# Layer 3 attention: one compact turn of P, K = 32 products per head and batch into four banks, q and k turned into banks of their own, another order

### What is the reference?

```python
h = _ln(x, ln1_g, ln1_b) + shift
qkv = (h @ Wqkv.T).reshape(b, n, 3, H, HD)
q = _ln(qkv[:, :, 0].transpose(0, 2, 1, 3), qn_g, qn_b)
k = _ln(qkv[:, :, 1].transpose(0, 2, 1, 3), kn_g, kn_b)
v = qkv[:, :, 2].transpose(0, 2, 1, 3)
scores = jnp.einsum('bhnd,bhmd->bhnm', q, k) / jnp.sqrt(jnp.float32(HD))
attn = jax.nn.softmax(scores, axis=-1)
o = jnp.einsum('bhnm,bhmd->bhnd', attn, v)
o = o.transpose(0, 2, 1, 3).reshape(b, n, H * HD)
x = x + o @ Wout.T
tok = x.reshape(-1, d)
gate = jax.nn.softmax(tok @ Wgate.T, axis=-1)
...
```

### What was edited?

- P is turned by one instruction over all 128 partitions into a compact tile (each 32 x 32 block in place), and no block-diagonal tile has to be zeroed.
- Weighted values are products of K = 32 (one sequence), M = 64, N = 32, four per head, 64 per tile, where there were 16 of K = 128, N = 128. Sequence b goes to bank 2 + b, so one round holds all heads. Two copies bring them to SBUF, two banks each.
- q is turned into banks 0 and 1, k into 2 and 3 (those of their own projections). Output goes to bank 4, the tail to bank 0.
- The order of the work of all three engines in a step is another, with the residual of tile t-1 last on VectorE.
- `keep_busy(n, b)`, n matmuls of zeros in bf16, 128x512, now stands in the last step and behind the loop, 29 in all.

```diff
@@ -114,8 +114,8 @@
...
         V3 = AR2[:, 5 * TOK:5 * TOK + 3 * W3].rearrange("p (b n) -> p b n", b=3)
-        PTB = sb("PTB", 2 * H3 * P)
-        PTB3 = PTB[:, :].rearrange("p (b h n) -> p b h n", b=2, h=H3)
+        PTB = sb("PTB", TOK + TOK // 2)
+        PT3 = PTB[:, 0:2 * H3 * N].rearrange("p (b u c n) -> p b u c n", b=2, u=2, c=C3)
         EX = sb("EX", 2 * 512)
@@ -124,7 +124,7 @@
...
         OA = sb("OA", TOK)
-        O3 = OA[:, :].rearrange("p (c n) -> p c n", c=C3)
+        O3 = OA[:, :].rearrange("p (b c n) -> p b c n", b=BT, c=C3)
         ST = sb("ST", 4 * 2 * H3)
@@ -303,7 +303,6 @@
...
                                         hmask[:, HA:NH].unsqueeze(2).broadcast_to([P, NH - HA, P]), ALU.mult).then_inc(sem("kbd_p"), 1)
-            nc.gpsimd.memset(PTB[:, :], 0.0).then_inc(sem("ptb_zero"), 1)
@@ -571,41 +570,44 @@
             def queries(t):
...
                 if t >= 1:
-                    pe.wait_ge(sem("q3n"), t)
+                    pe.wait_ge(sem("q3t"), 2 * t)
                 for i in range(2):
...
             def keys(t):
-                if t >= 1:
-                    pe.wait_ge(sem("k3n"), t)
+                if t >= 2:
+                    pe.wait_ge(sem("o3"), 2 * t - 3)
+                elif t == 1:
+                    pe.wait_ge(sem("k3t"), 2)
                 for i in range(2):
...
             def values3(t):
-                if t >= 1:
-                    pe.wait_ge(sem("k3t"), 2 * t)
+                if t >= 2:
+                    pe.wait_ge(sem("o3"), 2 * t - 2)
+                elif t == 1:
+                    pe.wait_ge(sem("v3s"), 1)
                 for i in range(2):
...
-            def turn(t, src, ready, n_ready, free, n_free, done):
...
-                pe.wait_ge(sem(ready), n_ready)
-                for k in range(2):
-                    pe.wait_ge(sem(free), n_free[k])
-                    for c in range(4 * k, 4 * k + 4):
-                        m = pe.transpose(PS[:, 4 + k, (c % 4) * P:(c % 4 + 1) * P], src[:, c * P:(c + 1) * P], ident)
-                    m.then_inc(sem(done), 1)
+            def turn(t, s, nm):
...
+                pe.wait_ge(sem(nm + "n"), t + 1)
+                if s == 0 and t >= 3:
+                    pe.wait_ge(sem("tail_read"), t - 2)
+                for c in range(C3):
+                    m = pe.transpose(PS[:, 2 * s + c // 4, (c % 4) * P:(c % 4 + 1) * P], QK3N[s][:, c * P:(c + 1) * P], ident)
+                    if c % 4 == 3:
+                        m.then_inc(sem(nm + "tp"), 1)
             def scores3(t):
...
                     pe.wait_ge(sem("hn"), 8)
-                if t >= 2:
-                    pe.wait_ge(sem("x3"), t - 1)
-                if t >= 3:
-                    pe.wait_ge(sem("tail_read"), t - 2)
+                if t >= 1:
+                    pe.wait_ge(sem("shifted3"), t)
                 for c in range(C3):
@@ -617,34 +619,33 @@
...
-            def av3(t, rnd):
-                if rnd == 0:
-                    pe.wait_ge(sem("pt3"), t + 1)
-                    if t + 1 < NT:
-                        pe.wait_ge(sem("shifted3"), t + 2)
-                    else:
-                        pe.wait_ge(sem("x3"), t)
-                        pe.wait_ge(sem("tail_read"), t - 1)
-                else:
-                    pe.wait_ge(sem("o3"), 2 * t + 1)
-                for c in range(4 * rnd, 4 * rnd + 4):
+            def av3(t):
+                pe.wait_ge(sem("pt3"), t + 1)
+                pe.wait_ge(sem("v3s"), min(t + 2, NT))
+                if t >= 1:
+                    pe.wait_ge(sem("x3"), t)
+                for c in range(C3):
                     for u in range(2):
-                        h = 2 * c + u
-                        m = mm(PS[64 * u:64 * u + 64, 6 + (c % 4) // 2, 256 + (c % 2) * P:256 + (c % 2 + 1) * P],
-                               V3[:, t % 3, h * HD3:(h + 1) * HD3], PTB3[:, t % 2, h, :], start=True, stop=True)
+                        for b in range(BT):
+                            r = slice(32 * b, 32 * b + 32)
+                            h = 2 * c + u
+                            m = mm(PS[64 * u:64 * u + 64, 2 + b, 32 * c:32 * c + 32], V3[r, t % 3, h * HD3:(h + 1) * HD3],
+                                   PT3[r, t % 2, u, c, :], start=True, stop=True)
                 m.then_inc(sem("av3"), 1)
             def out3(t):
                 pe.wait_ge(sem("o3"), 2 * t + 2)
+                pe.wait_ge(sem("v3s"), min(t + 3, NT))
                 for c in range(C3):
-                    m = mm(PS[:, 7, 256:256 + P], WO3[:, c * P:(c + 1) * P], O3[:, c, :], start=(c == 0), stop=(c == C3 - 1))
+                    m = mm(PS[:, 4, 0:P], WO3[:, c * P:(c + 1) * P], O3[:, :, c, :], start=(c == 0), stop=(c == C3 - 1))
                 m.then_inc(sem("out3"), 1)
             def tail(t):
                 pe.wait_ge(sem("x3"), t + 1)
-                mm(PS[:, 6, 256:256 + E], XA[:, t * P:(t + 1) * P], W3S[:, P + 4 * W3:P + 4 * W3 + E], start=True, stop=True)
-                pe.transpose(PS[:, 6, 384:512], XA[:, t * P:(t + 1) * P], ident).then_inc(sem("tail"), 1)
+                pe.wait_ge(sem("q3n"), min(t + 4, NT))
+                mm(PS[:, 0, 0:E], XA[:, t * P:(t + 1) * P], W3S[:, P + 4 * W3:P + 4 * W3 + E], start=True, stop=True)
+                pe.transpose(PS[:, 0, P:2 * P], XA[:, t * P:(t + 1) * P], ident).then_inc(sem("tail"), 1)
@@ -655,31 +656,35 @@
...
                 elif step == START3 + 3:
-                    turn(0, QK3N[0], "q3n", 1, "v3s", (1, 1), "q3tp")
+                    turn(0, 0, "q3")
                 elif step == START3 + 4:
-                    turn(0, QK3N[1], "k3n", 1, "q3t", (1, 2), "k3tp")
+                    turn(0, 1, "k3")
             queries(1)
-            for t in range(NT + 1):
-                if t < NT:
-                    scores3(t)
-                if t + 1 < NT:
-                    values3(t + 1)
-                    keys(t + 1)
+            for t in range(NT):
+                scores3(t)
                 if t >= 1:
-                    av3(t - 1, 0)
-                if t + 1 < NT:
-                    turn(t + 1, QK3N[0], "q3n", t + 2, "v3s", (t + 2, t + 2), "q3tp")
-                if t >= 1:
-                    av3(t - 1, 1)
-                    out3(t - 1)
-                if t + 1 < NT:
-                    turn(t + 1, QK3N[1], "k3n", t + 2, "q3t", (2 * t + 3, 2 * t + 4), "k3tp")
+                    av3(t - 1)
                 if t >= 2:
                     tail(t - 2)
-                if t + 2 < NT:
-                    queries(t + 2)
-            pe.wait_ge(sem("tail_read"), NT - 1)
+                if t + 1 < NT:
+                    keys(t + 1)
+                    turn(t + 1, 0, "q3")
+                    values3(t + 1)
+                    if t + 2 < NT:
+                        queries(t + 2)
+                    turn(t + 1, 1, "k3")
+                else:
+                    keep_busy(4, 1)
+                if t >= 1:
+                    out3(t - 1)
+            keep_busy(4, 1)
+            av3(NT - 1)
+            tail(NT - 2)
+            keep_busy(4, 1)
+            out3(NT - 1)
+            keep_busy(3, 1)
             tail(NT - 1)
+            keep_busy(14, 1)
...
             for t in range(NT):
@@ -935,19 +940,20 @@
             def turned3(t, s, g, b_, nm, ks=(0, 1)):
...
                     act.wait_ge(sem(nm + "p"), 2 * t + k + 1)
-                    A(QK3[:, t % 2, s, 4 * k:4 * k + 4, :].rearrange("p c n -> p (c n)"), bank(4 + k),
+                    A(QK3[:, t % 2, s, 4 * k:4 * k + 4, :].rearrange("p c n -> p (c n)"), bank(2 * s + k),
                       ACT.Identity, bias=vcol(b_), scale=vcol(g)).then_inc(sem(nm), 1)
             def exp3(t):
...
-            def out3(t, rnd):
-                act.wait_ge(sem("av3"), 2 * t + rnd + 1)
+            def out3(t):
+                act.wait_ge(sem("av3"), t + 1)
                 if t >= 1:
                     act.wait_ge(sem("out3"), t)
-                A(O3[:, 4 * rnd:4 * rnd + 4, :].rearrange("p (k c) n -> p k (c n)", k=2), PS[:, 6:8, 256:512],
-                  ACT.Identity).then_inc(sem("o3"), 1)
+                for k in range(2):
+                    A(O3[:, 2 * k:2 * k + 2, :, :].rearrange("p b c n -> p b (c n)"), PS[:, 2 + 2 * k:4 + 2 * k, 0:C3 * N],
+                      ACT.Identity).then_inc(sem("o3"), 1)
             def rs3(t, s, nm):
@@ -955,7 +961,7 @@
             def values3(t):
...
                 if t >= 3:
-                    act.wait_ge(sem("av3"), 2 * (t - 2))
+                    act.wait_ge(sem("av3"), t - 2)
                 A(V3[:, t % 3, :].rearrange("p (k n) -> p k n", k=2), PS[:, 4:6, :], ACT.Identity).then_inc(sem("v3s"), 1)
@@ -971,26 +977,23 @@
...
                     turned3(0, 1, "l3_kg", "l3_kb", "k3t")
-            for t in range(NT + 1):
-                if t + 1 < NT:
-                    square3(t + 1, 0, "q3")
-                    rs3(t + 1, 0, "q3")
-                if t < NT:
-                    exp3(t)
```

(71 more changed lines are left out.)

### What did one profiled run look like?

One profiled execution on the slowest core, in us unless ns is written; L12 is line 12 of the kernel. 1 busy time (PEld: TensorE's weight loads), 2 busy tenths in 40 slices (PEclk: granted clock), 3 DMA queues, 4 the chain that ended last, 5 costly groups with the idle time before them and its releaser, 6 DMA issues.

```text
span 380.3 us, 7066 instructions
## 1 busy us (share of the span) xinstructions
PE 268.7 (71%) x2920; PEld 163.5 (43%) x2920; DVE 234.6 (62%) x460; ACT 191.4 (50%) x352; POOL 73.0 (19%) x76
## 2 busy tenths in 40 slices
PE   8876976764673657797869988799895750028865
PEld 3444622221231323233435665565664640028865
DVE  0777994523554674515666787588788248885533
ACT  2679754267667725374646476365662124002630
POOL 6084620105405700000000000000001010024652
PEclk9989996967867666899969999999997775555999
DMA  8970140000000000000000000000000001001232
GB/s 277 430 308 2 48 178 2 0 0 0 0 2 0 3 0 3 0 0 0 2 2 2 2 2 9 9 3 9 10 0 11 7 14 55 1 7 29 29 75 58
DMA packets 7583, 15.07 MB, mean 40 GB/s; under 512 B 1280, under 2 KB 6272, under 8 KB 6912
## 3 DMA queue, kind: packets, MB, share of 16 engines
q1 hardware_dynamic: 6000, 13.24, 9.4%
q0 software_dynamic: 832, 0.79, 1.3%
q10 hardware_dynamic: 720, 0.61, 0.5%
HBM read 12.79 MB, written 1.84 MB: 38 GB/s over the span
## 4 chain that ended last, share of the span: by engine, by line
PE 34%; DVE 23%; issue 19%; ACT 11%; DMA 8%; POOL 3%; SPq 1%; POOLq 0%; DVEq 0%; ACTq 0%
DMA W3S<-in_w 4%; PE PS L640 4%; PE PS L633 3%; PE PS L576 3%; PE PS L599 3%; DVE ST L1242 3%; PE PS L427 3%; PE PS L616 3%; DMA out<-WK,IDX 3%; DVE PTB L1358 3%; PE PS L512 2%; PE PS L519 2%; ACT AR L823 2%; DVE AR L1249 2%; ACT OA L949 2%
## 5 line engine op out<-in xcount | busy, mean ns | idle before, releaser
L304 POOL TENSOR_TENSOR AR<-WK,CO 128x1280 f32<-128x1280 f32 x16 | 38.0, 2386 | 62.3 <-DVE WK L1180 36.2
L427 PE MATMUL PS<-AR,QT 128*32 128x512 f32 x128 | 21.7, 754 | 18.9 <-POOL AR L304 13.5
L313 POOL MEMSET AR<- 128x8 bf16 x8 | 1.0, 125 | 154.5 <-ACT AR L938 154.5
L816 ACT ACTIVATE AR<-WK,CO 128x128 f32<-128x128 f32 x96 | 29.5, 390 | 1.6 <-DVE WK L1180 1.5
L938 ACT ACTIVATE AR<-PS,V 128x512 f32<-128x512 f32 x32 | 23.9, 771 | 9.9 <-PE PS L599 9.8
L1249 DVE TENSOR_TENSOR AR<-PS,ST 128x1024 f32<-128x1024 f32 x16 | 19.6, 1225 | 11.4 <-ACT ST L788 11.4
L599 PE MATMUL PS<-CO,AR 128*128 128x128 f32 x128 | 18.2, 287 | 8.9 <-DVE AR L1249 6.5
L1283 DVE STREAM_TRANSPOSE PTB<-EX 32x512 f32<-32x512 f32 x32 | 22.4, 700 | 0.4
L1009 ACT ACTIVATE OA<-PS,V 128x128 f32<-128x128 f32 x8 | 3.7, 457 | 36.8 <-PE PS L723 36.8
L640 PE MATMUL PS<-OA,W3S 128*128 128x128 f32 x128 | 18.0, 298 | 5.6 <-ACT OA L949 5.6
L633 PE MATMUL PS<-PTB,AR 128*64 128x128 f32 x256 | 19.3, 297 | 3.5 <-DVE EX L1262 1.6
(11 more groups left out here) (282 smaller groups left out, 617.6 us busy)
## 6 DMA issues: line engine op xcount, KB each, us to landing
W3S<-in_w SPq DMA_DIRECT2D x1, 2116.0 KB, 16.2
W<-in_w SPq DMA_DIRECT2D x1, 2048.0 KB, 11.3
FC<-in_wm SPq DMA_DIRECT2D x1, 2048.0 KB, 19.8
W<-in_wm SPq DMA_DIRECT2D x1, 2048.0 KB, 7.4
W<-in_w SPq DMA_DIRECT2D x1, 1152.0 KB, 7.8
XA<-in_xT SPq DMA_DIRECT2D x1, 512.0 KB, 5.1
B<-in_b2s SPq DMA_DIRECT2D x1, 512.0 KB, 20.0
out<-PT SPq DMA_DIRECT2D x8, 64.0 KB, 1.5
```

Of the source, the lines that this page charges most:

```text
L304: nc.gpsimd.tensor_tensor(KBD[:, n % 2, HA:NH, :], SQ[:, c:c + P].unsqueeze(1).broadcast_to([P, NH - HA, P]), hmask[:, HA:NH].unsqueeze(2) ...
L427: m = mm(PS[32 * b:32 * b + 32, 4 + n % 2, :], QT[:, c + 32 * b:c + 32 * b + 32], KBD[:, n % 2, :, 32 * b:32 * b + 32], start=True, stop=True)
L816: m = A(KBD[:, n % 2, h, :], SQ[:, c:c + P], ACT.Identity, scale=hmask[:, h:h + 1])
```

### How long did it take before?

| what | value |
|---|---|
| median of 3 runs | 381.56 us (380.95 to 388.18) |
| profiled execution, its own time | 382.12 us |
| its span | 380.3 us |
| TensorE busy (PE) | 268.7 us, 71% |
| weight loads (PEld) | 163.5 us, 43% |
| VectorE busy (DVE) | 234.6 us, 62% |
| ScalarE busy (ACT) | 191.4 us, 50% |
| mean granted TensorE clock | 0.847 of full |

### Faster or slower?

Change in run time: +2.6%.

The kernel takes 393.02 us (median of 4 runs, 390.46 to 399.81) against 382.66 us before (4 runs): ratio 1.0264, 95% interval 1.0173 to 1.0354. The profiled execution took 393.38 us, its span is 391.6 us (380.3 before).

The account below looks back on a forecast made before the run. TensorE was taken to pace the loop, with a new circle binding each steady tile at 13.65 us. Savings of 3.3 (six tiles), 2.5 (first tile) and 5.5 us (end) sum to 11.3, less 1.2 charged: likeliest 371.5 us, 366 to 377.5.

Parts of the forecast that it names:

- The turn of P and the order: Steady loop: four P turns of 0.700 us become one of about 0.7; 0.55 us less a tile, 3.3 over six.
- the circle: Steady loop: weighted values, keys, turned q, queries(t+2), squares, scaling of q, residual, back to weighted values; 13.65 us a tile.
- The first tile: First of eight tiles, partly at half clock: 16.0 us before, 13.5 expected, 2.5 us less.
- The small products themselves: Weighted values in each tile: 128 small instructions take 1.4 us instead of 2.2, saving TensorE 0.8 us.
- The waits for instructions: Dense scores and weighted values: probable instruction fetch, seen once as a 2.44 us stall in the scores; 1.2 us charged.
- The clock: No clock loss charged in the middle tiles; at the end, a clock kept up was part of 5.5 us less.
- The end: Last scores to last residual: 18.3 us becomes about 12.8 by one turn, one round and a clock kept up; 5.5 less.
- The way to the other side: Loop stalls of 2.4 us in most tiles (seven more, 17 us) plus half-clock fillers: about 390 us; slower: 0.06.

### Why was the prediction wrong?

**The main cause.** The change makes the weighted values of a tile out of 64 products of K = 32 and N = 32, right behind the 64 small products of the scores, in place of 16 of K = 128. Each block alone ran 128 matmul and 128 weight-load instructions in 1.3 to 1.5 us, and where one packet of 256 instructions ended within them, the next came too late: TensorE stood 16.1 us in the loop with nothing that the profile names to wait for, each time until 2.2 to 2.6 us after an instruction packet had started, and behind these blocks its clock was at 1.2 GHz in six of eight tiles. With 16 large products put back and all else of the change kept (the laying of P for them left out), the kernel took 371.97 us in place of 393.02 (0.969 of the kernel before in place of 1.026), and the waiting fell to 2.8 us.

**The turn of P and the order: right.** The prediction gave a tile without a stall 13.65 us, by a circle through weighted values, queries, their squares, the scaling of q and the residual. The one such tile of the changed kernel takes 13.74 us (234.20 to 247.94), and with 16 large products 13.73 us; in both the weighted values do wait for the residual that closes the circle, for 0.72 and 0.62 us. The circle's other links were not tested one by one. The first tile was forecast at 13.5 us, measured 12.7 (16.0 before). For the loop 110.7 us follow from the forecast (122.0 less 11.3); with 16 large products it took 111.7 us. The turn of P went from four times 0.700 us to one of 0.702.

**The small products themselves: right.** 1.4 us a tile was taken for the block; unstalled and at full clock it takes 1.49 us (15.6 us for the eight blocks in all, most of them broken by stalls and partly at low clock). But that is the size that mattered least.

**The waits for instructions: the step that failed.** The prediction saw one wait of 2.44 us in the scores before, named instruction fetch as the probable reason, saw that the two dense blocks would now follow each other, and charged 1.2 us for the whole loop. TensorE waited 16.1 us (3.3 before, so 12.8 us more): seven times ahead of or within the weighted values and four times in the scores. The two marks that bind it to the instructions, 256 of them from stall to stall and a 16 KB packet of the instruction queue that starts 2.2 to 2.6 us before TensorE goes on, were only looked for afterwards, though the 2.44 us wait of the kernel before has the second of them too (packet at 243.90 us, next matmul at 246.28). One wait in eight tiles was read as a rare event; it was a cost that appears when a boundary falls into a dense stretch, and the change doubled that stretch. When the kernel before got its scores twice, it stalled in each of eight tiles and lost 37 us, some 10 us of them the second set's own work.

**The clock: a term that was missing.** The prediction counted on the same clock in the middle tiles, and on a better one at the end. The keys of the loop took 22.7 us of TensorE, against 13.9 us with 16 large products; the turns 17.7 against 15.0. That is 11.5 us, about as much as the 13.3 us of additional waiting. The two together, 24.8 us, are about the 23.0 us by which the two loops differ (134.7 and 111.7 us); besides, the output projection took 1.4 us more (17.2 against 15.8) and the weighted values themselves 2.1 us less (15.6 against 17.7). The low clock came with the stalls: in the changed kernel it fell in each of the six tiles that stood over 1 us, and with the output projection moved between the two blocks in the three tiles with a 2 us stall and in none of the four without. Whether small products can bring it down alone isn't settled: with half as many of them, of M = 128, it fell in a tile that shows no stall, in one execution of a kernel whose times spread from 382.5 to 398.2 us.

**The end: half right.** 12.8 us were forecast from the last scores to the last residual. It took 15.4 us (303.58 to 318.99; 18.3 before), with stalls of 1.9 us, and an output projection of 3.42 us at low clock where the fillers should have kept it up. With 16 large products it was 13.6 us. The fillers ahead of the gate cost nothing visible: the part behind the last residual became 1.5 us shorter.

**The way to the other side was the way it went.** A stall in most tiles was named with about 390 us, at a chance of 0.06. Its mechanism was right for the stalls (they came in six of the seven tiles with both blocks), it had no low clock in the loop, and its chance was far too low. The fillers at half clock ahead of the gate, that were part of it, did not come.

**What stays open.** That a crossing costs 2.4 us in one tile and 0.2 us in another follows from how much work TensorE still has when the packet starts; what decides when it starts does not show. It was between 0 and 211 instructions ahead of the crossing in the changed kernel. Putting 1.9 us of long matmuls between the two blocks left three stalls in the tiles that it touches and gave no time (392.4 us), so it is not a simple limit of blocks per time. That the wait is for instructions is concluded from the spacing, the packets and their times, and the response to the number of instructions; no record names it.

### What carries over to other kernels?

Count the instructions of a dense TensorE stretch beside its arithmetic: a form with fewer and larger products can win by far though its block takes longer (1.97 us against 1.49 us here, and 21 us less in all). A single wait of 2 us without a named reason inside a block of tiny products is a warning of what doubling that block will cost. And a stretch of tiny products that stalls can leave a low clock to the large ones behind it, so price both.

### What did the runs show of the hardware?

- Instructions between consecutive stalls in a dense stretch: 256, with packets of 16 KB on the instruction queue (23 packets with 16 large products, 25 with 32 small, 29 with 64 small, and 31 with the old kernel's scores made twice: one more for each 256 more instructions).
- TensorE went on 2.2 to 2.6 us after the start of the packet in each of the eleven waits of the changed kernel, and 2.3 to 2.9 us in the nine stalls with the scores made twice. A wait is about that time less the work that TensorE still had: 0.2 to 2.4 us in the changed kernel, up to 2.8 with the scores made twice, and none for seven of 18 packets.
- 128 matmul records of 64x32 by 32 columns passed in 1.29 us, 10 ns from start to start; each took its operands from one of two groups of 64 partitions and wrote to one of four groups of 32.
- The granted clock fell from 1.00 to 0.50 of full in each of nine tiles in which a stretch of 64x32 and 32x64 records stood for 1.1 to 2.5 us (changed kernel, and the one with the projection moved), and in none of five in which it stood for 0.2 us or less. In one execution of the kernel with half as many products it fell within 64 records of 32x128 by 32 columns with no idle time among them by its records.
